# Attention stacks of 128 rows with constant pad rows, in place of stacks of 96 and 98 rows

### What is the reference?

```python
xn = layer_norm(x, norm_w, norm_b)
q = (xn @ q_w + q_b).reshape(Bx, Tx, H, -1)
k = (xn @ k_w + k_b).reshape(Bx, Tx, H, -1)
att = jnp.einsum('bnhl,bmhl->bnmh', q, k)
att = att + (1.0 - mask) * -1000000.0
att = jax.nn.softmax(att, axis=2)
y = jnp.einsum('bnmh,bmhl->bnhl', att, v).reshape(Bx, Tx, Dx)
...
```

### Which lines change?

The shift rows move from rows 96 and 97 to 126 and 127. Rows 66 to 125 hold 0 in q and 1 in k. The maxima contract rows 0 to 125, the scores rows 0 to 127. GpSimd writes the constants in another order and over more partitions.

```diff
 ROW_MASK = 64
-ROW_MAX = 96
-ROWS_SCORE = 96
-ROWS_SHIFTED = 98
+ROW_PAD = 66
+ROW_MAX = 126
+ROWS_SCORE = 126
+ROWS_SHIFTED = 128
...
-                for i, (rows, value) in enumerate(((qs[g][ROW_MASK:ROW_MAX, :, :], 1.0),
-                                                   (ks[g][ROW_MASK:ROW_MAX, :, :], 0.0),
-                                                   (ks[g][ROW_MAX:ROWS_SHIFTED, :, :], 1.0))):
+                for i, (rows, value) in enumerate(((qs[g][ROW_MASK:ROWS_SHIFTED, :, :], 0.0),
+                                                   (qs[g][ROW_MASK:ROW_PAD, :, :], 1.0),
+                                                   (ks[g][ROW_MASK:ROWS_SHIFTED, :, :], 1.0))):
                     pool.memset(rows.bitcast(F32), value).then_inc(stack_set, 1)
```

### What did one profiled run look like?

How to read it: one execution, slowest core, us unless ns; L and a number is a source line. 1 busy time by engine, 2 the same in 40 slices (tenths; PEclk the granted TensorE clock), 3 DMA queues, 4 the chain that set the end, 5 groups by cost and what they waited for, 6 DMA issues and landing times.

```text
span 501.8 us, 6379 instructions
## 1 busy us (share of the span) xinstructions
PE 417.8 (83%) x2033; PEld 249.0 (50%) x2033; DVE 336.0 (67%) x776; ACT 274.0 (55%) x510; POOL 97.1 (19%) x220
## 2 busy tenths in 40 slices
PE   3858989998998999979989999799899968237834
PEld 0624645343554666635556756355456634135723
DVE  5488779486778877756888777568777431553443
ACT  3310667363677748565677485757566765312521
POOL 6971100000052300030433000303230022101000
PEclk9765899998989999959989999799999979565876
DMA  7642300402230022113300220113000001100001
GB/s 230 219 132 87 119 2 3 150 24 86 87 105 1 1 90 84 46 41 106 129 3 1 87 85 28 61 67 126 1 3 0 4 1 42 63 0 1 0 1 42
DMA packets 22329, 29.56 MB, mean 59 GB/s; under 512 B 3404, under 2 KB 12436, under 8 KB 22296
## 3 DMA queue, kind: packets, MB, share of 16 engines
q1 hardware_dynamic: 21030, 28.11, 17.1%
q10 hardware_dynamic: 1074, 1.05, 0.6%
q0 software_dynamic: 192, 0.01, 0.0%
HBM read 9.75 MB, written 2.10 MB: 24 GB/s over the span
## 4 chain that ended last, share of the span: by engine, by line
PE 62%; DVE 18%; ACT 11%; issue 5%; POOL 3%; DMA 1%; DVEq 0%; ACTq 0%
PE w_ps L1069 16%; PE m_ps L1242 13%; PE y_ps L1270 11%; PE s_ps L1254 8%; DVE negmax L994 5%; PE w_ps L1092 4%; DVE stats_last L747 2%; ACT zn L659 2%; PE m_ps L1069 2%; PE w_ps L1210 1%; ACT probs L687 1%; ACT k_sb L627 1%; PE w_ps L1202 1%; ACT x_in L659 1%; PE w_ps L1184 1%
## 5 line engine op out<-in xcount | busy, mean ns | idle before, releaser
L994 DVE TENSOR_REDUCE negmax<-m_ps 128x1 f32<-128x512 f32 x256 | 170.2, 683 | 74.3 <-PE m_ps L1242 73.6
L687 ACT ACTIVATE probs<-s_ps 128x512 f32<-128x512 f32 x256 | 147.6, 597 | 120.5 <-PE s_ps L1254 119.8
L1242 PE MATMUL m_ps<-k_stack,q_stack 96*128 96x512 f32 x256 | 125.2, 498 | 14.1 <-DVE negmax L994 10.6
L1254 PE MATMUL s_ps<-q_stack,k_stack 98*128 98x512 f32 x256 | 106.3, 420 | 3.3 <-ACT probs L687 3.3
L1242 PEld LDWEIGHTS m_ps<-k_stack,q_stack 96*128 96x128 f32 x256 | 52.0, 204 | 91.1 <-DVE negmax L994 61.9
L1270 PE MATMUL y_ps<-probs,v_aug 128*32 128x512 f32 x512 | 73.6, 643 | 0.0
L1254 PEld LDWEIGHTS s_ps<-q_stack,k_stack 98*128 98x128 f32 x256 | 50.3, 198 | 15.8 <-ACT probs L687 9.2
L464 POOL TENSOR_TENSOR newton_last<-rstd_last 128x4 f32<-128x4 f32 x27 | 5.3, 198 | 247.7 <-DVE rstd_last L763 246.3
L1092 PE MATMUL w_ps<-ident,zn 128*128 128x128 f32 x88 | 22.2, 360 | 24.5 <-ACT zn L659 24.1
L1069 PE MATMUL w_ps<-w_hi,at_hi 128*128 128x256 f32 (+1 forms) x78 | 26.6, 341 | 7.0 <-DVE at_lo L875 4.2
L1092 PEld LDWEIGHTS w_ps<-ident,zn 128*128 128x128 f32 x88 | 13.7, 174 | 33.4 <-issue 26.0
(11 more groups left out here) (249 smaller groups left out, 679.0 us busy)
## 6 DMA issues: line engine op xcount, KB each, us to landing
q_stack<-qk_hi SPq DMA_DIRECT2D x32, 128.0 KB
q_stack<-qk_lo SPq DMA_DIRECT2D x32, 128.0 KB
k_stack<-qk_hi SPq DMA_DIRECT2D x32, 128.0 KB
k_stack<-qk_lo SPq DMA_DIRECT2D x32, 128.0 KB
x_res<-in_x SPq DMA_DIRECT2D x4, 512.0 KB, 3.7
out<-x_res SPq DMA_DIRECT2D x4, 512.0 KB, 3.0
x_in<-in_x SPq DMA_DIRECT2D x3, 512.0 KB, 3.7
embw<-in_L_cond_emb_w SPq DMA_DIRECT2D x1, 1024.0 KB, 7.6
```

The costliest lines, as they stand in the source:

```text
L687: act.activation(probs[:, k % 2, j, :], s_ps[j % 2][:, :], ACT.Exp).then_inc(S["exp"], 1)
L994: dve.tensor_reduce(negmax[:, g % 2, TT * j + t:TT * j + t + 1], m_ps[M_BANK[TT * h + t]][:, :], AX.X, ALU.max, negate=True).then_inc(S["m ...
L1242: pe.matmul(m_ps[M_BANK[TT * h + t]][:, :], qs[g][0:ROWS_SCORE, j, P * t:P * t + P], ks[g][0:ROWS_SCORE, j, :], start=True, stop=True).the ...
L1254: pe.matmul(s_ps[j % 2][:, :], ks[g][0:ROWS_SHIFTED, j, P * c:P * c + P], qs[g][0:ROWS_SHIFTED, j, :], start=True, stop=True).then_inc(S[" ...
```

### How long did it take before?

| | |
|---|---|
| median of 3 runs | 505.84 us (501.98 to 507.79) |
| the profiled execution | 503.57 us, span 501.8 us |
| mean granted TensorE clock | 0.886 |
| PE busy | 417.8 us (83%) |
| PEld busy (weight loads) | 249.0 us (50%) |
| DVE busy | 336.0 us (67%) |
| ACT busy | 274.0 us (55%) |
| POOL busy | 97.1 us (19%) |
| chain that ended last | PE 62%, DVE 18%, ACT 11%, issue 5% |

### Faster or slower?

Run time went down by 0.74%.

| | before | after |
|---|---|---|
| median of 11 executions each | 504.12 us | 500.69 us |
| lowest to highest | 501.13 to 507.79 us | 497.51 to 503.63 us |
| ratio | | 0.9926, 95% interval 0.9896 to 0.9955 |
| mean granted clock of the executions | 0.886 (the profiled one) | 0.900 (0.893 to 0.909) |

The account below looks back on a forecast made before the run. The prediction took TensorE to bound the middle of each batch and VectorE's reductions the start. Matmuls, memsets and transfers summed to 0 us on 505.84 us, perhaps a microsecond less by the clock: 505 us, range 499 to 510.

Parts of the forecast that it names:

- A matmul's time does not follow its rows: Maxima and score matmuls: steps of 0.23 to 0.24 us whatever the row count; 512 times 0.00 us, bound 5 us.
- Taller memsets cost nothing: GpSimd's 12 constant memsets: time does not follow the partitions, 1797 to 1967 ns for 32 and 2 rows; adds 0 us.
- The clock: TensorE's granted clock, middle: low after gaps, not from low row counts; gain thought unlikely; chance of faster 0.22.
- perhaps a microsecond less: Whole kernel: the small gain by the clock allowed beside the sum of 0 us on 505.84 us.
- At most 10 us come back by the clock: First two hundred microseconds of the middle: if taller contractions keep the clock up, about 495 us; chance of faster 0.22.
- The strongest way to slower: TensorE's path: wider rows read and switch more, 0.015 us more per matmul step, 513 us; chance of slower 0.15.

### Why the prediction held, and which step of it failed

The change made the maxima's matmuls contract 126 rows in place of 96 and the scores' 128 in place of 98, with pad rows that add zero. The prediction gave 505 us with a range of 499 to 510.

The main cause of the measured outcome (500.69 us against 504.12, ratio 0.9926, and 0.9967 when repeated): matmuls that contract more rows are equally long, but TensorE keeps its 2.4 GHz in more of the stretches where it has been waiting. The granted clock averaged 0.900 over the 11 executions of the changed kernel, and 0.891 over 29 of the kernel before in a later set. Most of the effect was already had at 96 and 98 rows, which is why so little was left to gain: lowering the heights to 80 and 82 cost 3.1% (518.34 us), to 66 and 68 4.3% (523.41 us, clock 0.833 to 0.848), while the last 30 rows up to 126 and 128 gave 0.3 to 0.7%. The large effect of the height is shown by these runs; that the same cause makes the small gain is supported by 128 rows in the scores alone (ratio 0.9971, 0.9947 to 0.9994), and its size is close to the noise.

- **A matmul's time does not follow its rows: 0.00 us for 512 matmuls.** Right. The mean of the maxima's matmul went from 498 to 496 ns and that of the scores from 420 to 421 ns, and the steps from start to start at full clock are still 0.23 us. The Trainium skill, "TensorE: Matmul & The Clock Gate", section "Step-by-step: what each phase is for", says of the weight load that its time follows the columns and not the rows. The trace agrees: the median load for the maxima is 188 ns with 96 rows and with 126, and 189 ns with 66.
- **Taller memsets cost nothing.** Right: the median is 1799 ns over 64 rows and 1800 ns over 32 or 2.
- **The clock: "I think this unlikely, as the low clock follows gaps and not low row counts."** This is the step that failed: it put the gain by the clock at nothing, or "perhaps a microsecond less", because it held the row counts to have no part in the drops. The drops looked at do stand behind waits, but the rows of the matmuls around them count too. After a wait of 1.26 us the kernel of 66 and 68 rows fell to 1.2 GHz and its eight products took 1.93 us. With 96 and 98 rows, the same instructions at the same spacing and a wait of 1.27 us, the clock stayed at 2.4 GHz and they took 1.07 us. The three constants in which these two kernels differ took the median from 503.17 to 523.41 us. The Trainium skill, "TensorE: Matmul & The Clock Gate", section "What's actually happening", says that a hardware block sets the clock by how busy TensorE has recently been. The drops behind waits agree with it; the pair just told, and the times with it, speak against busy time alone as the measure here, as the number of rows changed the outcome at equal busy time.
- **At most 10 us come back by the clock in the 200 us from 60 to 260 us, about 495 us.** As a bound it held. In these windows the clock rose from 0.97 to 1.00 and from 0.93 to 0.95 in the profiled traces, worth 5 us, which this execution lost again later. The gain of the ratios is 1.7 to 3.7 us (0.33 to 0.74% of some 502 to 504), and the lowest execution took 497.07 us.
- **The strongest way to slower, 0.015 us more for each matmul, 513 us.** It did not happen: the steps are 0.23 us at 126 and 128 rows.
- **The time, 505 us with a range of 499 to 510.** 500.69 us lies inside, 1.7 us above the lower edge, and this is partly luck. Of the 4.3 us between forecast and measurement, about 1 is the starting point (505.84 us from 3 executions, rounded to 505; 11 executions gave 504.12 us), and for the 3.4 us of gain the sum had only "perhaps a microsecond less".

The new values of the constants are not the cause: with them and with heights 96 and 98 the ratio was 1.0006 (0.9981 to 1.0032). Nor are the ones in the added rows of k: with zeros in both operands at heights 126 and 128 the ratio was 0.9962 (0.9929 to 0.9995), 22 us below the kernel of 66 and 68 rows.

What stays open: whether the maxima's rows add anything to the scores' (128 rows for the scores alone gave 0.9971, the whole change 0.9926 and 0.9967), how the step between the kernels of 80 and 82 and of 96 and 98 rows comes about, which holds 3 of the 4% in question, and how large the gain is, 0.3 or 0.7% or less. The two shift rows also moved with the heights in the kernels of 66 and 68 and of 80 and 82 rows; no run moves them alone.

### What carries over to other kernels?

A matmul that contracts 66 to 126 rows took as much time here as one of 128, and low contractions also cost clock where TensorE has waits: try padding the operands with rows that add zero, if the constants can be written once. Look for a gain where contractions are low (66 to 82 rows here: 3 to 4%), not where they are 96 rows or more (under 1%). And compare distributions over many executions: the two profiled spans of this change were both 501.8 us, and a drop seen at 121 us in one trace was missing in the trace of another kernel with the same heights.

### What did the runs show of the hardware that was not expected?

- More than TensorE's busy time bears on the granted clock: three constants of the program (heights 96 and 98 to 66 and 68), with no instruction added or removed, moved the mean clock from 0.89 to 0.84 and the time by 20 us (503.17 to 523.41 us).
- Added rows whose products are all 0 x 0 keep the clock up about as well as rows of 0 x 1: 0.890 to 0.910 and 0.893 to 0.912 over the executions.
- Executions of one kernel differ by some microseconds together with the clock: in the later set three executions of the changed kernel took 497.1 us at a clock of 0.912, one 498.3 us at 0.906, one 500.3 us at 0.899 and six 502.2 to 503.3 us at 0.893.
